# Zero rows, tile table, first slot loads and activation tables around the expert tiles of a two-layer attention kernel

## The diff under test

- The copy of the next free slots (`tail`) is taken after item 13 instead of item 15. From there 352 rows per expert (2 x 112 + 128) are zeroed, all eight writes on SyncE's queue, ahead of the a1 weights; before it was 128 rows each, half of them issued by ScalarE. The scatter of item 14 waits for the zeros.
- In the iteration after the last item, `assign_slots` of item 14 stands behind item 15's normalization instead of in front of its statistics.
- `route_vector` is cut in two: the tiles' table first, the tokens' indices and weights (`route_tokens`) after the weights' copies of the first three tiles.
- `load_a1` (eight rows of parameters and two weights, ten transfers) stands behind the loads of tiles 3 and 4 (counted from 0) instead of in front.
- Three one-element activations `table(...)`: Gelu ahead of the expert tiles, Exp ahead of a1, Exp ahead of a2.

```diff
+LATE = 2
...
+        def table(func):
+
+            ae.activation(junk3[:, :], k["eps"][0:1, :], func)
...
             step(2, ve.tensor_tensor(next_slot, bank[0:S, E:2 * E], next_slot, ALU.add))
+            if is_item(b, B - 1 - LATE):
+                ve.tensor_copy(tail[:, :], next_slot[0:1, :]).then_inc(c_tl.sem, 1)
...
             ge.wait_ge(*c_xs(b))
+            if is_item(b, B - LATE):
+                ge.wait_ge(*c_tails(0))
             pool_gate()
...
-                if g == 2 and has(it - 2):
+                if g == 2 and has(it - 2) and not is_item(it, B):
                     assign_slots(it - 2, ring0.bank("rank"))
...
                     nr.apply(it - 1, X[:, it - 1, :], xr)
+                if g == 3 and is_item(it, B):
+                    assign_slots(it - 2, ring0.bank("rank"))
...
-            ve.tensor_copy(tail[:, :], next_slot[0:1, :]).then_inc(c_tl.sem, 1)
...
             ve.tensor_copy(junk[:, word("vector")], eidf[:, 0:1]).then_inc(c_idx.sem, 1)
 
+        def route_tokens():
+
+            def step(ins):
+                chain(ins)
+                chain.settle()
             flat = slot[:, :, :].rearrange("p k b -> p (k b)")
...
-        def zero_tails(eng, experts):
+        def zero_tails(eng):
             eng.wait_ge(*c_tl(0))
-            for e in experts:
-                at = eng.value_load(tail[0:1, e:e + 1], min_val=0, max_val=E * ROOM - P)
-                eng.dma_start(slots_x[bass.ds(at, P), :], zeros[:, 0, :]).then_inc(c_tails.sem, 16)
+            n = LATE * S + P
+            for e in range(E):
+                at = eng.value_load(tail[0:1, e:e + 1], min_val=0, max_val=E * ROOM - n)
+                eng.dma_start(slots_x[bass.ds(at, n), :].rearrange("(p r) c -> p r c", r=4),
+                              zeros[0:n // 4, 0:4, :]).then_inc(c_tails.sem, 16)
...
         def moe_sync(it):
-            if is_first(it):
-                load_a1()
             for u in range(R):
                 j, r, turn_ = tile_of(it, u, -3)
                 if has(turn_, TILES // R):
                     m_load(j, r, turn_)
+                if is_first(it) and u == 1:
+                    load_a1()
...
                     m_weights(j, r, turn_)
+                if is_first(it) and u == 1:
+                    route_tokens()
...
                 dma(slots_x[E * ROOM:SLOTS, :].rearrange("(p r) c -> p r c", p=P), zeros, c_fill)
+                zero_tails(eng)
                 eng.wait_ge(*x0.tr(B - 1))
                 for n, dst in (("wq", wq1), ("li1", a1_li1), ("li2", a1_li2), ("li3", a1_li3)):
                     dma(dst, blocks(t["a1_" + n]), s_wa1)
-                zero_tails(eng, range(0, E, 2))
...
-                zero_tails(eng, range(1, E, 2))
                 route_scalar()
+                table(ACT.Gelu)
                 pipelined(eng, moe_scalar, TILES // R, ahead=1)
+                table(ACT.Exp)
                 pipelined(eng, a1_scalar, B, ahead=2, behind=1)
                 pipelined(eng, f1_scalar, GROUPS, ahead=1, peel=1)
+                table(ACT.Exp)
                 pipelined(eng, a2_scalar, B, ahead=1, behind=2)
```

More of the change, by code:

```diff
@@ L73, in is_first, with is_item @@
     return isinstance(item, int) and item == 0
+def is_item(item, which):
+    return isinstance(item, int) and item == which
 class Turns:
@@ L169, in program @@
             at += w
-        junk, junk2 = sb("junk", [1, 64]), sb("junk2", [1, 64])
+        junk, junk2, junk3 = sb("junk", [1, 64]), sb("junk2", [1, 64]), sb("junk3", [1, 1])
         turn = dict(vector=0, gpsimd=0)
```

## What the kernel has to compute

```python
x = x + L0_xattn(_layernorm(x), ctx, Wq, Wkv, Wo)          # 16 heads, 375 keys per item
# L0_ffn: the experts
logits = einsum('th,eh->te', layernorm(x), router_w)
topk_logits, topk_idx = top_k(logits, 2)
probs = softmax(topk_logits)
hmid = gelu(einsum('th,efh->etf', x, w1) + b1)              # 256 -> 512, per expert
y    = einsum('etf,ehf->eth', hmid, w2) + b2                # 512 -> 256
x = x + sum over the two chosen experts of probs * y
x = x + L1_xattn(_layernorm(x), ctx, ...)                   # a1: causal self attention with its
                                                            # own MLP (f1), a2: cross attention (f2)
x = x + L1_ffn(_layernorm(x), Wg, w1, w2)                   # f3
```

## Where the time went without the edit

| what | value |
|---|---|
| median of 3 runs | 1510.08 us (1505.93 to 1510.13) |
| the profiled execution's own time, and its span | 1508.82 us, 1506.9 us |
| PE / DVE / ACT / POOL busy over the span | 91% / 59% / 49% / 27% |
| granted TensorE clock, 340 to 370 us | 0.50 of full speed |
| granted TensorE clock, 370 to 375, 375 to 380, 380 to 385, 385 to 390 us | 0.88, 0.80, 0.51, 1.00 |
| PE busy in 360 to 365, 365 to 370, 375 to 380 us | 0.00, 2.77, 0.97 us of 5.00 |
| item 14's slot assignment on DVE | 347.35 to 348.40 us, then item 15's statistics |
| share of the 16 DMA engines' time in use, 325 to 335 us | 0.01 |

### Profiler output for the unedited kernel

The page is one execution under the profiler, slowest core; times in us unless marked ns, Lnnn a source line. Parts: engine busy times, 40 slices in busy tenths (PEclk is TensorE's granted clock), DMA queues, the critical chain, the costliest instruction groups (busy, mean ns, idle before and its releaser), DMA issues.

```text
span 1506.9 us, 38154 instructions
## 1 busy us (share of the span) xinstructions
PE 1364.2 (91%) x11646; PEld 1018.7 (68%) x11647; DVE 889.0 (59%) x2446; ACT 731.4 (49%) x2345; POOL 399.5 (27%) x932
## 2 busy tenths in 40 slices
PE   6999999994999568888989989999999998998999
PEld 4767676763899456766757667777677775675666
DVE  4889998984222267787620148788878874123201
ACT  3666666661344146666631246666666665211211
POOL 0112222211000267777410113343333432001000
PEclk9999999995999879999989999999999999999899
DMA  3111111135122100000400000000000000000000
GB/s 103 45 46 50 50 31 50 50 99 190 61 70 71 43 19 20 18 12 18 154 1 6 4 8 12 7 10 5 10 7 8 10 0 2 1 1 1 13 12 25
DMA packets 42771, 50.62 MB, mean 34 GB/s; under 512 B 4704, under 2 KB 36176, under 8 KB 42576
## 3 DMA queue, kind: packets, MB, share of 16 engines
q1 hardware_dynamic: 39056, 41.89, 9.0%
q0 software_dynamic: 3072, 7.34, 1.6%
q10 hardware_dynamic: 576, 0.52, 0.1%
HBM read 37.69 MB, written 12.06 MB: 33 GB/s over the span
## 4 chain that ended last, share of the span: by engine, by line
PE 37%; issue 34%; POOL 17%; DVE 8%; DMA 1%; ACT 1%; POOLq 1%; SPq 1%; DVEq 0%; ACTq 0%
PE psum L1408 7%; PE psum L1387 7%; PE psum L937 4%; PE psum L915 4%; PE psum L373 3%; PE psum L342 3%; DVE nmax L349 2%; POOL junk L226 2%; DVE work L388 2%; PE psum L420 2%; POOL arena L1053 2%; POOL work L1021 1%; POOL arena L1056 1%; PE psum L432 1%; POOL arena L1061 1%
## 5 line engine op out<-in xcount | busy, mean ns | idle before, releaser
L358 ACT ACTIVATE wa<-psum,nmax 112x375 f32<-112x375 f32 x512 | 286.2, 571 | 196.7 <-DVE nmax L349 178.6
L349 DVE TENSOR_REDUCE nmax<-psum 112x2 f32<-112x750 f32 x256 | 227.4, 929 | 41.7 <-PE psum L342 39.9
L373 PE MATMUL psum<-const,wa 112*125 112x112 f32 x1536 | 246.1, 284 | 3.5 <-DVE work L490 0.5
L373 PEld LDWEIGHTS psum<-const,wa 112*125 112x125 f32 x1536 | 201.2, 190 | 34.9 <-issue 22.9
L388 DVE COPY work<-psum 125x448 f32<-125x448 f32 x256 | 156.7, 614 | 5.1 <-PE psum L373 5.0
L342 PE MATMUL psum<-work 32*112 32x375 f32 x1024 | 120.4, 524 | 6.7 <-issue 3.6
L226 POOL TENSOR_TENSOR junk<-const 1x1 f32<-1x1 f32 x256 | 49.6, 194 | 286.4 <-DMA slots_y<-work 153.5
L401 PEld LDWEIGHTS psum<-work 125*32 125x32 f32 x3072 | 70.3, 110 | 70.3 <-issue 55.3
L1408 PE MATMUL psum<-arena 128*112 128x256 f32 x512 | 113.2, 380 | 0.8 <-ACT arena L1397 0.6
L1408 PEld LDWEIGHTS psum<-arena 128*112 128x112 f32 x512 | 90.0, 177 | 22.9 <-issue 2.3
L358 ACT ACTIVATION_READ_ACCUMULATOR wa<-psum,nmax (+1 forms) x512 | 103.7, 202 | 0.0
(11 more groups left out here) (232 smaller groups left out, 2529.9 us busy)
## 6 DMA issues: line engine op xcount, KB each, us to landing
work<-slots_x SPq DMA_DIRECT2D x35, 128.0 KB, 2.0
slots_y<-work SPq DMA_DIRECT2D x35, 128.0 KB, 1.7
arena<-in_w1e SPq DMA_DIRECT2D x16, 256.0 KB, 2.7
arena<-in_w2e SPq DMA_DIRECT2D x16, 256.0 KB, 3.2
work<-in_ctxT SPq DMA_DIRECT2D x16, 187.5 KB, 2.4
work<-in_ctx SPq DMA_DIRECT2D x16, 187.5 KB
wa<-in_a_li SPq DMA_DIRECT2D x2, 1024.0 KB, 8.1
arena<-in_a_li SPq DMA_DIRECT2D x2, 1024.0 KB, 8.8
```

The costliest lines, as they stand in the source:

```text
L349: ve.tensor_reduce(nmax[:, 2 * p:2 * p + 2], psS[0:S, r:r + 2, 0:L], AX.X, ALU.max, negate=True).then_inc(self.mx.sem, 1)
L358: ae.activation(self.Pr[:, 2 * (p % 4) + i, :], psS[0:S, r, 0:L], ACT.Exp, bias=nmax[:, 2 * p + i:2 * p + i + 1], accum_out=sums[:, bass.d ...
L373: ins = te.transpose(bank[0:LK, i * S:(i + 1) * S], self.Pr[:, 4 * (g % 2) + r, kb * LK:(kb + 1) * LK], ident[0:S, 0:S])
```

## Forecast, written ahead of the run

Nothing near the change was taken as throughput-bound: TensorE starves between attention and expert tiles and its clock halves. Terms 2.7 + 7.8 + 0.7 - 1.0 = 10.2 us off the profiled 1508.8 us gave 1499 us, range 1493 to 1505.

## Measured

Change in run time: -0.71%.

| kernel | median | range | ratio to before, 95% interval |
|---|---|---|---|
| before | 1509.77 us (5 runs) | 1505.93 to 1510.13 | |
| the change | 1499.12 us (5 runs) | 1495.49 to 1500.30 | 0.9929 [0.9917, 0.9942] |

The change is faster by 10.65 us. The profiled execution took 1495.49 us, the fastest of its five, with a span of 1493.6 us; its mean granted TensorE clock was 0.969, against 0.964 in the profile before.

The account below looks back on a forecast made before the run.

Parts of the forecast that it names:

- The fourth tile's load: Expert stage: moved ahead of ten weight transfers, it ends TensorE's 5.35 us idle time and half-clock projections, 7.8 us saved.
- The first load 2.7 us earlier: Start of the expert tiles: with zeros written two items earlier, first slot load at 361.4 us instead of 364.15 us.
- moving item 14's slot assignment: Chain before the first tile load: moving this DVE work takes about 1 us off.
- Gelu's table: Ahead of the expert tiles: its 1.28 us load lies inside the fourth tile's wait and adds nothing of its own.
- The Exp tables: Two early Exp table loads, ahead of a1 and a2: may give 0 to 2 us, say 0.7 us.
- the sixth tile's wait: Expert stage: the sixth tile's load, now behind the weights, lands near 378 us; about 0.5 us lost.
- the larger zero writes beside item 13's scatter: Before item 15's reciprocals: 352 instead of 128 rows per expert compete with that scatter; about 0.5 us lost.
- The rival named: Sixth tile's wait gives back all 7.8 us, larger writes hold last attention item 5 us: 1512 us; slower had chance 0.04.

## Looking back

### Why the prediction was right, and which of its terms were not

**The main cause of the measured 10.65 us** is where two things stand in their queues: the ten transfers of a1's parameters and weights in front of the fourth tile's load, and activation table loads in front of the work that waits for them. With the transfers behind the loads, TensorE's wait of 5.35 us for the fourth tile and the half clock after it are gone, 7.3 us in the traces; with Exp's table loaded early, the change's profile gains another 3.2 us where a1 starts. A kernel that has only the new order of loads and the early tables took 1499.83 us (ratio to before 0.9937, interval 0.9916 to 0.9957), the whole change 1499.12 us (0.9929, 0.9917 to 0.9942). The order alone gave 1504.39 us.

**The time forecast, 1499 us in a range of 1493 to 1505, held**; the terms that made it did not all hold.

*The fourth tile's load (forecast 7.8 us): right in mechanism, and in size by the trace; by the medians too large.* TensorE waited 5.35 us for it, then did an up-projection in 3.62 us at half clock. With the order of the loads alone changed, the way from the first tile's transpose to the fourth tile's up-projection shrank from 19.50 to 12.24 us. That is 7.3 us by the traces; the median of ten runs moved by 4.6 us (ratio interval 0.9955 to 0.9984, 2.4 to 6.8 us), which does not reach 7.8 us. Executions of that one kernel differ by 7 us, and only one of the ten was traced, so where the slower ones lose it stays open.

*The first load 2.7 us earlier: wrong.* The forecast was that the load would then wait only for the last scatter and the tiles' table, both near 362 us. It did wait for these two, but they came at 363.29 and 363.22 us, and the load was issued at 364.26 us, 0.1 us later than before. The step that failed is that nothing would hold back what they wait for. Two parts of the term came as forecast: moving item 14's slot assignment took 1.1 us off the way (the change started item 15's output projection 0.15 us later than the kernel before, and item 15's statistics 0.93 us earlier), and without the wait for the zeros the load follows the table after 1.0 us where it took 2.3 us. What the forecast left out is what the zero writes push back on their own queue: they were issued over 13.26 us, the 3 MB of a1 weights behind them started at 346.02 us instead of 341.91 us, and so were still under way while item 14's scatter landed. It took 5.86 us, and the slots of item 15 waited 2.01 us for it. With those four weights moved among the expert tiles the scatter was done 2.7 us after its issue began, and the first load went out at 360.86 us: 3.4 us earlier than in the change, 1.0 us of which that execution was ahead before the scatter.

On the sharing itself, the Trainium skill, "DMA: Bandwidth & Descriptors", section "Queues, rings and completion order", says that a DMA engine takes turns between the queues that have work for it. The scatter's 5.86 us beside the weights is in keeping with that; at which grain the turns are taken no run here shows.

*Gelu's table (forecast nothing of its own): too low, by 1 us at most.* It lay inside the wait for the fourth tile, but with that wait gone it becomes the next one: with the order of the loads alone changed TensorE waits 0.99 us for ScalarE, which had just loaded the table for 1.28 us. With the tables added, that wait is gone; the same stretch is only 0.3 us shorter (11.90 against 12.24 us), since half clock lasted longer in that execution (0.50 in 371 to 372 us, against 1.00). A cost that is hidden by a wait can come up when the wait is removed.

*The Exp tables (forecast 0.7 us): too small.* Without them the change took 1502.91 us, 3.8 us more (by the ratios to the kernel before 0.4%, 6 us). The term was priced as an instruction of 1.28 us and at most its own length per load. Before, TensorE waited 1.71 us at a1's start for the first Exp behind the load, worked 1.41 us out of 4, and then had half its clock for the next 4 us. With the table loaded early the clock there was lower for a shorter time or not at all, and the lead over the kernel before (how much earlier the same instruction starts) rose there by 1.7 to 4.1 us in five traces, where it fell by 0.2 to 0.9 us in two without it. All that the traces show of it comes from a1's table: at a2 the change's lead stays (13.43 us at the first item, 13.41 us at the third).

*The costs (forecast 0.5 us for the sixth tile's wait and 0.5 us for the larger zero writes beside item 13's scatter): near.* The sixth tile waited for nothing in the change's trace, and 0.68 us in the one without the Exp tables. Item 13's scatter beside the zeros kept GpSimd waiting 4.64 us instead of 1.73, and the transpose of item 15's reciprocals came at 342.21 us instead of 341.68, in an execution that was 0.31 us ahead at the step before (336.07 against 336.38 us): 0.8 us lost, of which 0.5 us is left at item 15's output projection (344.87 against 344.72 us).

So the sum was right by luck: errors of like size had opposite signs. By the traces the first load gave 2.8 us less and Exp's table some 3 us more than forecast; by the medians the fourth tile's term gave less as well, and the tables more. The rival named, that the sixth tile would give the gain back, did not occur.

### What to carry to other kernels

Price a transfer's new place by what it puts behind itself, not only by the wait that it removes: the fourth tile's load behind ten weight transfers cost 5.35 us and the clock after it, and the zero writes, moved ahead for the first tile's sake, pushed 3 MB of weights into the time of a scatter and won nothing. An activation table load in front of the first use at a seam cost more than its 1.28 us here, since TensorE idled behind it and then worked at half clock; a one-element activation in ScalarE's idle time took most of that off. Look at what will wait next before calling a cost hidden.

### What the runs showed of the hardware

**The number of partitions of a write decides how many DMA engines it keeps busy.** Writes from SBUF to DRAM with 4 KB per partition: 88 partitions kept 0.67 of the DMA engines' time busy and moved 199 GB/s, 96 partitions 0.91 and 268 GB/s, 116 partitions 0.27 and 106 GB/s (each over the same 6 us, other traffic included). The Trainium skill, "DMA: Bandwidth & Descriptors", section "Why a DMA increments its semaphore by 16 and not by 1", says that a transfer is spread over the largest number of engines up to 16 that divides the outer size of both its sides: 11 for 88, 16 for 96, 4 for 116. The shares agree: 11/16 is 0.69 and 4/16 is 0.25. The kernel whose zeros were written in 116 partitions, three items ahead, took 1517.46 us where the change took 1499.12 us.

**One kernel's executions differ by 7 to 13 us, and the slower ones have a lower mean clock.** In ten runs with the order of the loads alone changed, the three fastest (1498.94 to 1501.10 us) had mean granted clocks of 0.970 to 0.966, the other seven (1503.45 to 1506.27 us) 0.965 or 0.964. Fourteen runs of the kernel before ran from 1500.65 us at 0.969 to 1513.67 us at 0.960. Which of the two brings the other about is not shown. The profiled lead of the change, 13.3 us between spans, is 2.7 us more than its median's; 2.1 us of it came in the seam between a1 and its MLP, which the change does not touch, where the mean granted clock over corresponding 50 us was 0.86 before and 0.93 after.
